# Attention with exponentials on two engines: value matmuls of the ScalarE groups issued two sets at a time

**Trace summary.** How to read it: one execution, slowest core, us unless ns; L and a number is a source line. 1 busy time by engine, 2 the same in 40 slices (tenths; PEclk the granted TensorE clock), 3 DMA queues, 4 the chain that set the end, 5 groups by cost and what they waited for, 6 DMA issues and landing times.

```text
span 936.7 us, 16510 instructions
## 1 busy us (share of the span) xinstructions
PE 860.5 (92%) x6226; PEld 217.6 (23%) x6226; DVE 783.2 (84%) x982; ACT 814.6 (87%) x941; POOL 85.3 (9%) x117
## 2 busy tenths in 40 slices
PE   6388899999999999999999999999999999996677
PEld 5221111111111111111111111111111111125366
DVE  7559688899989998999899998999899989943445
ACT  3289799999999999999999999999999999980233
POOL 1233255000000000000000000000000000000325
PEclk9599899999999999999999999999999999996679
DMA  7564125520054000000440000000000000006130
GB/s 186 168 154 143 59 66 84 99 79 1 11 62 55 2 1 1 2 1 1 56 70 2 1 1 1 1 1 1 1 1 2 1 1 2 1 1 188 57 98 17
DMA packets 38697, 39.28 MB, mean 42 GB/s; under 512 B 4922, under 2 KB 34525, under 8 KB 38036
## 3 DMA queue, kind: packets, MB, share of 16 engines
q1 hardware_dynamic: 37748, 36.57, 17.4%
q0 software_dynamic: 864, 1.59, 0.5%
HBM read 27.47 MB, written 10.77 MB: 41 GB/s over the span
## 4 chain that ended last, share of the span: by engine, by line
PE 73%; ACT 11%; issue 5%; DVE 4%; DMA 3%; POOL 2%; SPq 2%; POOLq 0%; ACTq 0%; DVEq 0%
PE O L774 37%; PE S L717 23%; ACT work L1006 11%; PE O L717 4%; PE S L972 2%; PE S L981 1%; PE O L819 1%; SPq L417 1%; PE O L849 1%; DVE work L1253 1%; DMA work<-in_ctx_dram 1%; POOL slot_rows L679 1%; DMA k_parts<-work 1%; POOL work L601 1%; PE S L905 1%
## 5 line engine op out<-in xcount | busy, mean ns | idle before, releaser
L1006 ACT ACTIVATE work<-S 128x1024 f32<-128x1024 f32 x844 | 776.5, 1101 | 19.8 <-PE S L717 18.7
L774 PE MATMUL O<-work,vres 128*9 128x512 f32 x3432 | 457.9, 597 | 0.0
L717 PE MATMUL S<-qst,kst 51*128 51x512 bf16 x1672 | 307.0, 386 | 17.8 <-issue 2.2
L717 PEld LDWEIGHTS S<-qst,kst 51*128 51x128 bf16 x1672 | 73.7, 93 | 482.2 <-ACT work L1006 474.5
L1131 DVE TENSOR_SCALAR scratch<-O 128x512 int32<-128x512 f32 x138 | 95.2, 690 | 32.0 <-PE O L717 28.7
L1153 DVE SCALAR_TENSOR_TENSOR scratch<-scratch 128x1024 f32<-128x1024 f32 x92 | 114.0, 1240 | 0.0
L1158 DVE SCALAR_TENSOR_TENSOR scratch<-scratch 128x1024 f32<-128x1024 f32 x92 | 111.9, 1217 | 0.0
L1163 DVE SCALAR_TENSOR_TENSOR scratch<-scratch 128x1024 f32<-128x1024 f32 x92 | 111.9, 1216 | 0.0
L1169 DVE SCALAR_TENSOR_TENSOR scratch<-scratch 128x1024 f32<-128x1024 f32 x69 | 84.1, 1219 | 0.0
L774 PEld LDWEIGHTS O<-work,vres 128*9 128x9 f32 x3432 | 53.8, 88 | 120.5 <-issue 90.7
L717 PE MATMUL O<-qst,kst 51*128 51x512 bf16 x184 | 69.7, 379 | 1.0 <-DVE rest L1179 1.0
(11 more groups left out here) (175 smaller groups left out, 419.6 us busy)
## 6 DMA issues: line engine op xcount, KB each, us to landing
kst<-k_parts SPq DMA_DIRECT2D x36, 236.0 KB
k_parts<-work SPq DMA_DIRECT2D x14, 384.0 KB, 3.7
kst<-in_L_ffn_w_dram SPq DMA_DIRECT2D x16, 256.0 KB, 4.8
kst<-in_ctx_dram SPq DMA_DIRECT2D x5, 640.0 KB, 8.0
work<-in_ctx_dram SPq DMA_DIRECT2D x6, 512.0 KB, 5.9
slot_rows<-blank SPq DMA_DIRECT2D x15, 129.0 KB, 7.6
vres<-slot_rows SPq DMA_DIRECT2D x5, 387.0 KB, 5.2
kst<-k_parts SPq DMA_DIRECT2D x60, 32.0 KB
```

What stands on the lines that cost most here:

```text
L717: return nc.tensor.matmul(S[:, bank, :] if bank < S_SLOTS * TAKE else O[:, 1, :], kst[r, 2 * (g % 2) + j // 2, t * P:(t + 1) * P], qst[r, ...
L774: return nc.tensor.matmul(O[32 * j:32 * j + D + 1, 0, :], v, p, start=start, stop=stop, tile_position=(0, 32 * j))
L1006: nc.scalar.activation(probs[:, p0:p0 + count, :], S[:, s0:s0 + count, :], ACT.Exp).then_inc(exp_done, 1)
```

**Timings so far.**

- time, median of 3 (lowest to highest): 939.43 us (938.38 to 939.87)
- the profiled execution: time, span: 938.58 us, 936.7 us
- PE busy: 860.5 us (92%)
- ACT busy: 814.6 us (87%)
- DVE busy: 783.2 us (84%)
- exponentials (L1006): 844, 776.5 us busy, 1101 ns mean of one
- value matmuls (L774, ACT's groups): 3432, 457.9 us busy
- score matmuls (L717, ACT's groups): 1672, 307.0 us busy
- the chain that ended last: PE 73%, ACT 11%, issue 5%, DVE 4%

**Task.**

```python
qkv = (x @ w_qkv.T).reshape(B, N, 3, H, D).transpose(2, 0, 3, 1, 4)
q, k, v = qkv[0], qkv[1], qkv[2]
k = jnp.concatenate([extra_k, k], axis=2)      # extra_k, extra_v: the context
v = jnp.concatenate([extra_v, v], axis=2)
attn = softmax(einsum('bhnd,bhmd->bhnm', q * scale, k), axis=-1)
out = einsum('bhnm,bhmd->bhnd', attn, v).transpose(0, 2, 1, 3).reshape(B, N, C)
x = x + tanh(g_xattn[0]) * (out @ w_proj.T + b_proj)
x = x + tanh(g_ffn[0]) * ffn(layernorm(x))     # 8 experts, one per token
```

**Change tried.** Two value sets of ACT's groups are issued in a row on every fourth step, where one was issued on every second step; the first of the two is thus issued two steps later. A DVE value set is moved later to a step that is a multiple of four from the start of its unit, between the steps of the pairs.

```diff
-POLY_VALUES_AT = {max(POLY_STEP[d] + POLY_LAG, POLY_STEP[min(d + 1, POLY_ALL - 1)] + NEXT_LAG): d // 2 for d in range(1, POLY_ALL, 2)}
-LUT_VALUES_AT = {LUT_FIRST[u] + min(2 * k + 1, LUT_N[u] - 1) + (LAG if k else FIRST_LAG): (u, k)
-                 for u in UNITS_ALL for k in range(LUT_SETS[u])}
+def between_pairs(u, step):
+    return step + (LUT_FIRST[u] - step) % 4
+
+
+POLY_VALUES_AT = {between_pairs(UNIT_OF_POLY[d], max(POLY_STEP[d] + POLY_LAG, POLY_STEP[min(d + 1, POLY_ALL - 1)] + NEXT_LAG)): d // 2
+                  for d in range(1, POLY_ALL, 2)}
+LUT_VALUES_AT = {LUT_FIRST[u] + min(2 * k + 3, LUT_N[u] - 1) + (LAG if k else FIRST_LAG): (u, (k, k + 1)[:LUT_SETS[u] - k])
+                 for u in UNITS_ALL for k in range(0, LUT_SETS[u], 2)}
...
                 if step in LUT_VALUES_AT:
-                    lut_values(*LUT_VALUES_AT[step])
+                    u, pair = LUT_VALUES_AT[step]
+                    for k in pair:
+                        lut_values(u, k)
                 if step in POLY_VALUES_AT:
                     poly_values(POLY_VALUES_AT[step])
```

**After the run.** New time over old: 1.029, so slower.

The kernel takes 966.88 us (963.04 to 967.71), against 938.9 us for the kernel before beside it: 1.029 times as long (95% interval 1.026 to 1.032), 28 us slower. The matmuls, exponentials and DVE operations are the same ones.

What follows compares the result with a forecast made beforehand. The prediction took ACT, not PE, to bound the kernel. New doubles 12.6 us, minus old ones 2.8, plus lone DVE sets 6, gave about +16 us: 955 us, between 941 and 970.

Steps and rivals of the forecast that it cites:

- ACT and not PE sets the pace: Where the change acts: ACT is busy 99.5 us of every 100, at 0.917 us a group; PE's work isn't the limit.
- every pair: In the kernel before, PE was said to wait for ACT in every pair of groups.
- the one double of the kernel before: Once in 16 groups, a DVE value set follows an ACT set, with sixteen value matmuls between scores at 513.71 and 515.87 us.
- The cost of one pair: Two value sets in a row cost about 0.06 us; about 210 after cost 12.6 us, 46 before, 2.8 us, go.
- DVE keeps its slack: After the change, P slots and DVE were said to keep their slack; no cost was given.
- The DVE sets: 46 lone sets between doubles put scores about 0.2 us behind ACT's release: 9 us at most, counted as 6.
- the predicted +16 us: Whole kernel: 12.6 us for new doubles, minus 2.8 for old ones, plus 6 for lone DVE sets.
- The strongest way to the other side: If 0.06 us belongs to the DVE set and doubles fit ACT's 2.75 us queue: 937 us; no separate chance given.
- Slots of exponentials: The P slots, after the change, were said to keep their slack; no cost was given.

**Why the prediction was right in direction and short in size.**

**The cause.** The kernel is slower because two value sets in a row (1.83 us) hold back the scores that ACT needs next. ACT has three slots of scores. The scores just ahead of a pair can only be issued when the exponential three groups back is done (510.54 us in the trace). These scores, the pair and the next scores take PE until 513.14 us, 2.60 us, and ACT then needs 1.13 us to start an exponential and finish it. That is 3.73 us for four groups, where ACT alone needs 3.67 (0.917 us each). It misses by a little, but in every block. With one score group between the two sets of a pair, the same matmuls and more switches of PE, the kernel took 955.6 us instead of 966.9. With DVE's value matmuls cut to almost nothing besides, it took 941.4 us with the scores between and 957.3 us with the pairs, against 937.4 us for the kernel before in those runs.

**That ACT and not PE sets the pace was right.** The prediction held that PE's work was not the limit. PE showed 98% busy before and was most of the chain of waits, but in six of eight pairs of groups a score group waited for an exponential. The prediction said every pair, which is a little too much: behind the one double of the kernel before, PE issues two pairs of groups (scores at 515.87 and 517.38 us) without a wait. The change took 34 us from the busy time of the value matmuls (457.9 to 423.6 us), and the kernel got 28 us slower. With the DVE sets put behind the pairs, which gives runs of three sets and the fewest switches, it took 996.9 us. Only in the blocks with a lone DVE set, 3.88 us each, is PE's own work longer than ACT's.

The Trainium skill, "Perfetto Trace Analysis", section "Identifying the Most-Contended Engine", says that the busy share of the matmuls is no good measure of how close a kernel is to its roofline. The trace agrees: the same matmuls kept PE 98% busy before and 90.6% after, while ACT set the pace.

**The cost of one pair was right.** The prediction read 0.06 us per double (two value sets in a row) from the one place in sixteen groups of the kernel before where a DVE set follows an ACT set, and expected about 210 of them. In the kernel after, a block of four groups without DVE work takes 3.73 us from one pair to the next, 0.06 above ACT's 3.67.

**Two halves of a DVE group inside a block were overlooked.** The prediction said that DVE keeps its slack. But after a pair, PE runs several score groups back to back, and the second half of a DVE group must wait until DVE has taken the first out of its single bank (0.35 us of idle PE at 514.13 us; ahead of such halves PE was idle for 31.2 us in all, 1.0 us before the change). The scores that open the next pair stand behind it, and the block takes 3.76 us, 0.03 more. About half of the blocks are such ones, some 3 us in all by the rows. The Trainium skill, "TensorE: Matmul & The Clock Gate", Part 3, section "The mechanism", calls matmuls strictly first in, first out. By that rule ready scores can't pass the waiting half, and in this trace they start 0.19 us after it, at 514.32: the trace agrees.

**The DVE sets were sized a little low.** The prediction gave the 46 of them 0.13 us each above the cost of a pair, 6 us. A block with one takes 3.88 us, 0.15 more than 3.73, so 7 us for 46. Cutting their matmuls to 8 columns took 1.15 us from each unit, 8 us in seven (by the times, 1.029 became 1.018, about 10 us). Moving them was still right: put back on their old steps behind a pair they made the kernel 30 us slower (one run), and the move alone, without pairs, left it at 939.2 us.

**The change from one unit to the next was left out of the sum, and this is the largest miss.** The prediction multiplied the steady pattern by the number of groups. At the start of a unit two pairs stand three groups apart, with the 1.05 us matmul of the sums between, and these three groups take 3.75 us where three exponentials need 2.75. A unit loses 3.70 us in all, of which the steady blocks explain 2.6; the other 1.1 us, times seven, is 7.5 us. With the first pair one step earlier the kernel took 961.3 us, and a unit 0.70 us less. The other 0.4 us of a unit was not tried by itself; the trace shows one more narrow place, the last pair of a unit with its lone last set one score group behind, where six groups take 6.15 us instead of 5.50. With one score group between the two sets of a pair, a unit still took 2.10 us more than before, and about half of that was where the units change.

So the predicted +16 us (955 us, between 941 and 970) became +28 (966.9 us). About 5 us of the difference come from the steady blocks: sixteen groups took 15.13 us instead of 14.73, and (15.13 - 14.73) x 844 / 16 is 21 us instead of 16. The rest comes from the changes of units. The direction and the mechanism were right; the sum was short because its list of terms was not complete, and that the time still fell into the range owes something to the width of the range.

**The strongest way to the other side**, at 937 us, was that a double just fits into ACT's queue and the loss belongs to the DVE set alone. It fell: with the DVE sets cut, the kernel with pairs still took 1.8% longer than before, and a block with a cut set 3.73 us.

**Slots of exponentials were not in the way**, as predicted: half of ACT's value sets come two steps later now, but ACT waited for scores 29.1 us and for value matmuls 0.7 us. Splitting the pairs made half of the sets later still, and the kernel faster.

**What to carry to other kernels.**

When one engine feeds another through a few slots, count the longest work between two feeds against what the consumer has queued; saving switches on the feeder is worth nothing if it makes that stretch longer. Look at the sum over a few steps too, not only at one run: five short value sets in six steps starved ACT as a long run did. If such a pattern already stands somewhere in the trace, its cost can be read there and multiplied, but then walk through the starts and ends of each stage, where the spacing of steps is another one.

**What the runs showed of the hardware.**

A busy ACT hides being starved. In the kernel before, exponentials start about 0.904 us apart while scores are always there (504.3 to 515.1 us, twelve steps), and each record is 13 ns longer than the one before, until the queue runs dry once (name, count: ns min/median/max, first to last start):

```profile
L1006 ACT ACTIVATE work<-S x2: 1192/1198/1205, 514.2 to 515.1; 128x1024 f32<-128x1024 f32 x2
```

```profile
L1006 ACT ACTIVATE work<-S x2: 1028/1116/1205, 515.1 to 516.3; 128x1024 f32<-128x1024 f32 x2
```

The record at 515.1 is 1205 ns long, the next starts 1.2 us later and has 1028 ns again. Ends are 0.904 + 0.013 = 0.917 us apart, which is the pace. After the change the records grow no further than 1045 ns in the blocks shown (mean 1026 ns against 1101), since the queue runs dry in every block. So a shorter mean record was here the sign of a starved engine, not of a faster one, and the busy share (99.5 to 97.6) shows only half of the 4% fewer exponentials.

The Trainium skill, "ScalarE: Activation LUTs", section "What ACT_TABLE_LOAD costs", gives an ACTIVATE with immediate scale and bias 186 ns + 0.833 ns per column, and an overlap of about 93 ns between neighbours; for 1024 columns that is an estimate of 1039 ns alone and 946 ns back to back. The trace agrees with the first within 2% (1018 to 1045 ns in the blocks of after) and runs faster than the second, at 917 ns, and the measured pace decides.
